# A cross-network tower on one core: far products per tile, two of four layer-0 tiles in three fp32r passes, sums and a product moved within the step

### What does this kernel compute?

```python
x0 = inputs                  # [512, 32 fields, 32 dims]
prev = inputs
for W in (filter_0, filter_1):        # 1024 x 128, then 4096 x 128
    z = jnp.einsum('bhd,bmd->bhmd', x0, prev).reshape(b, h * m, d)
    cur = jax.nn.relu(jnp.einsum('bpd,pn->bnd', z, W[0]))
    prev = cur
    outs.append(cur)
result = jnp.sum(jnp.concatenate(outs, axis=1), axis=-1)
h = jnp.concatenate([result, dense_ctx], axis=1)
h = jnp.maximum(h @ W_top1 + b_top1, 0.0)
h = jnp.maximum(h @ W_top2 + b_top2, 0.0)
y = h @ W_top3
```

### What was edited?

The far product of a tile is formed once for its four strips (128 partitions: 4 column blocks of 32 fields, 512 columns), split into high and low halves, and spread to the layout of the far matmul by 12 DMA transfers; the first tile keeps the old way. From strip 3 on, layer-0 tiles 2 and 3 are multiplied into `ps0` while it is free, split into fp32r high (ScalarE) and low (VectorE) halves, and go through three fp32r matmuls each with the split weights, in place of one plain matmul. The product of tiles 0 and 1 of the strip after next moves from the head of a step to place 5 of the step before. The layer-1 sum (`add1`) moves from place 5 to 6, behind the layer-0 sum; `sum_dims0` from 3 to 4 and `sum_dims1` from 7 to 4 of the next step. The layer-0 matmuls move from slots 7, 8, 10, 11 to 9, 10, 11, 12. Turning x of the next tile moves one strip earlier, from bank `ps0` to `ps_four`.

```diff
-TILE_SLOTS = (7, 8, 10, 11)
+TILE_SLOTS = (9, 10, 11, 12)
+SPLIT_HIGH_SLOTS = (3, 7)
 FAR_SLOT = 13
-TURN_SLOT = 3
+TURN_SLOT = 7
+JOINT_HIGH_SLOT = 2
-FOUR_SLOT = 11
+FOUR_SLOT = 9
...
+            def spread_far(t):
+
+                sp.wait_ge(far_ready, far_count(t * PER_TILE))
+                sp.wait_ge(l0_done, t * PER_TILE)
+                for copy in range(FAR_DMAS):
+                    for e in range(BLOCKS):
+                        sp.dma_start(far[copy * FIELDS:(copy + 1) * FIELDS, :, e * P:(e + 1) * P].bitcast(F32),
+                                     joint[e * FIELDS:(e + 1) * FIELDS, copy // 2].bitcast(F32)
+                                     .rearrange("p (k c) -> p k c", c=P),
+                                     ).then_inc(far_spread, DMA)
...
+            def split_high(a, t):
+
+                act.wait_ge(l0_done, a)
+                act.wait_ge(z_ready, PIECES * a + 2 + t)
+                nc.scalar.copy(z_hi[:, t], ps0[:]).then_inc(z_hi_ready, 1)
...
                 else:
-                    tiles = near[piece // 2]
-                    nc.vector.tensor_tensor(z[:, tiles], x_shift[:, s, tiles],
-                                            ps_four[:].unsqueeze(1).to_broadcast([P, ST // 2, COLS]),
+                    t = WHOLE + piece - 1
+                    if a >= PLAIN_STRIPS:
+                        if piece == 1:
+                            dve.wait_ge(acc0_done, a)
+                        else:
+                            dve.wait_ge(z_lo_ready, SPLIT * (a - PLAIN_STRIPS) + 1)
+                    nc.vector.tensor_tensor(z[:, t] if a < PLAIN_STRIPS else ps0[:], x_shift[:, s, t], ps_four[:],
                                             ALU.mult).then_inc(z_ready, 1)
+
+            def split_low(a, t):
+                dve.wait_ge(z_hi_ready, SPLIT * (a - PLAIN_STRIPS) + t + 1)
+                nc.vector.scalar_tensor_tensor(out=z_lo[:, t], in0=ps0[:], scalar=1.0, in1=z_hi[:, t].bitcast(F32),
+                                               op0=ALU.mult, op1=ALU.subtract).then_inc(z_lo_ready, 1)
...
+            def joint_product(t):
+
+                dve.wait_ge(joint_in, t * JOINT_DMAS * DMA)
+                dve.wait_ge(far_ready, far_count(t * PER_TILE - 1))
+                nc.vector.tensor_tensor(z_far[:], x_far[:, 0], x_far[:, 1], ALU.mult).then_inc(z_far_ready, 1)
...
                     if a + 2 < STRIPS:
-                        if m < PIECES:
-                            product(a + 2, m)
-                        if m == 4:
+                        if m == 0 and a + 2 < PLAIN_STRIPS:
+                            product(a + 2, 0)
+                        if m == 0 and a + 2 >= PLAIN_STRIPS:
+                            product(a + 2, 1)
+                        if m == 1 and a + 2 < PER_TILE:
+                            far_product(a + 2)
+                        if m == 1 and a + 2 >= PER_TILE and (a + 2) % PER_TILE == 0:
+                            joint_low((a + 2) // PER_TILE)
+                        if m == 1 and a + 2 >= PLAIN_STRIPS:
+                            split_low(a + 2, 0)
+                        if m == 2 and a + 2 < PLAIN_STRIPS:
+                            product(a + 2, 1)
+                        if m == 2:
+                            product(a + 2, 2)
+                        if m == 3 and a + 2 >= PLAIN_STRIPS:
+                            split_low(a + 2, 1)
+                        if m == 4 and a + 2 < PER_TILE:
                             far_low(a + 2)
                         if m == 6:
                             take_cur0(a + 2)
                             add(acc0, acc0_done, a + 2, ps0[:])
-                    if m == 3 and a >= 1 and (a + 2) % PER_TILE == 0:
+                    if m == 5 and PLAIN_STRIPS <= a + 3 < STRIPS:
+                        product(a + 3, 0)
+                    if m == 4 and a >= 1 and (a + 2) % PER_TILE == 0:
                         sum_dims0((a + 2) // PER_TILE - 1)
-                    if m == (5 if a < STRIPS - 1 else 2) and a >= 1:
+                    if m == (6 if a < STRIPS - 1 else 2) and a >= 1:
                         add1(a - 1)
...
-                    if m == 7 and a >= 1 and a % PER_TILE == 0:
+                    if m == 6 and PER_TILE <= a + 3 < STRIPS and (a + 3) % PER_TILE == 0:
+                        joint_product((a + 3) // PER_TILE)
+                    if m == 4 and a > PER_TILE and a % PER_TILE == 1:
                         sum_dims1(a // PER_TILE - 1)
...
             def layer1(a, t):
-                pe.wait_ge(z_ready, PIECES * a + (1, 1, 3, 3)[t])
+                if a >= PLAIN_STRIPS:
+                    if t == 0:
+                        pe.wait_ge(z_lo_ready, SPLIT * (a - PLAIN_STRIPS + 1))
...
-                nc.tensor.matmul(ps0[:], w0[:, t, :], z[:, 1 + t, :], start=(t == 0), stop=False)
+                if a < PLAIN_STRIPS or t < WHOLE:
+                    nc.tensor.matmul(ps0[:], w0[:, t, :], z[:, t, :], start=(t == 0), stop=False)
+                else:
+                    n = t - WHOLE
+                    nc.tensor.matmul(ps0[:], w0_lo[:, n], z_hi[:, n], start=False, stop=False)
+                    nc.tensor.matmul(ps0[:], w0_hi[:, n], z_hi[:, n], start=False, stop=False)
+                    nc.tensor.matmul(ps0[:], w0_hi[:, n], z_lo[:, n], start=False, stop=False)
```

More of the change, by code:

```diff
@@ L51 @@
 ST = 4
-FAR = 0
 QUAD = 4
@@ L67 @@
 PIECES = 3
+WHOLE = 2
+SPLIT = ST - WHOLE
+PLAIN_STRIPS = 3
 W1_PARTS = 4
@@ L122, in build_cin_tower @@
         w1_lo = sb("w1_lo", [P, FIELDS * MAPS], F32R)
-        x_shift = sb("x_shift", [P, 2, 1 + ST, COLS])
+        x_shift = sb("x_shift", [P, 2, ST, COLS])
+        x_far = sb("x_far", [P, 2, COLS])
         x_four = sb("x_four", [P, 2, COLS])
-        z = sb("z", [P, 1 + ST, COLS])
-        far = sb("far", [3 * FIELDS, COLS], F32R)
+        z = sb("z", [P, ST, COLS])
+        z_hi = sb("z_hi", [P, SPLIT, COLS], F32R)
+        z_lo = sb("z_lo", [P, SPLIT, COLS], F32R)
+        w0_hi = sb("w0_hi", [P, SPLIT, MAPS], F32R)
+        w0_lo = sb("w0_lo", [P, SPLIT, MAPS], F32R)
+        z_far = sb("z_far", [P, COLS])
+        joint = sb("joint", [P, 2, COLS], F32R)
+        far = sb("far", [FAR_ROWS, PER_TILE, COLS], F32R)
         cur0_hi = sb("cur0_hi", [P, CUR, COLS], F32R)
@@ L144, in build_cin_tower @@
         bt2 = sb("bt2", [P, M2])
-        h1 = sb("h1", [P, M1, B])
-        h2 = sb("h2", [P, M2, B])
-        y_sb = sb("y_sb", [1, B])
+        h1 = x_shift[:, 0, 0:M1]
+        h2 = x_shift[:, 1, 0:M2]
+        y_sb = x_four[0:1, 0]
         ps0 = psum("ps0", [P, COLS])
@@ L154, in build_cin_tower @@
         w1_raw = scaled[:, 1].rearrange("p q b n -> p (q b n)")
-        far_whole = z[0:3 * FIELDS, FAR, :]
         DONE = (TILES - 1) * ROWS
@@ L185, in build_cin_tower @@
         z_ready = sem("z_ready")
+        far_in = [sem(f"far_in{s}") for s in range(2)]
+        joint_in = sem("joint_in")
+        z_far_ready = sem("z_far_ready")
+        w0_split_high = sem("w0_split_high")
+        w0_split = sem("w0_split")
+        z_hi_ready = sem("z_hi_ready")
+        z_lo_ready = sem("z_lo_ready")
         far_hi_ready = sem("far_hi_ready")
         far_ready = sem("far_ready")
+        far_spread = sem("far_spread")
         l0_done = sem("l0_done")
@@ L209, in build_cin_tower @@
         FOUR_DMAS = SHIFTS // ST
-        SHIFT_DMAS = SHIFTS // ST + FAR_ROWS // FIELDS
+        SHIFT_DMAS = SHIFTS // ST
+        FAR_DMAS = FAR_ROWS // FIELDS
+        JOINT_DMAS = 2 * BLOCKS
+        SPREAD_DMAS = FAR_DMAS * BLOCKS
         STORE_DMAS = FOLD + 1
@@ L233, in turned_in, with far_count @@
         def turned_in(a):
-            t, k = divmod(a + PER_TILE - 1, PER_TILE)
+            t, k = divmod(a + PER_TILE, PER_TILE)
             return t if k == 0 and 0 < t < TILES else None
+        def far_count(a):
+            return a + 1 if a < PER_TILE else PER_TILE + a // PER_TILE
         def turn_bank(first, last):
-            return act_sums[:, 0] if (first, last) == (0, 1) else ps0[:]
+            return act_sums[:, 0] if (first, last) == (0, 1) else ps0[:] if first else ps_four[:]
         block = ctx.enter_context(nc.Block())
@@ L296, in load_near @@
                     rows = slice(sq * FIELDS, (sq + 1) * FIELDS)
-                    sp.dma_start(x_shift[rows, a % 2, 1:].rearrange("p t c -> p (t c)"),
+                    sp.dma_start(x_shift[rows, a % 2].rearrange("p t c -> p (t c)"),
                                  bass.AP(at.tensor, at.offset + ST * sq * COLS,
@@ L312, in load_shift, with load_joint @@
                 load_near(a)
[L313 to L317, removed]
+                if a < PER_TILE:
+                    if a >= 2:
+                        sp.wait_ge(z_far_ready, a - 1)
+                    for copy in range(FAR_DMAS):
+                        rows = slice(copy * FIELDS, (copy + 1) * FIELDS)
+                        sp.dma_start(x_far[rows, s],
```

(130 more changed lines are left out.)

### What does the profiler show before the change?

One profiled execution on the slowest core, in us unless ns is written; L12 is line 12 of the kernel. 1 busy time (PEld: TensorE's weight loads), 2 busy tenths in 40 slices (PEclk: granted clock), 3 DMA queues, 4 the chain that ended last, 5 costly groups with the idle time before them and its releaser, 6 DMA issues.

```text
span 889.5 us, 13353 instructions
## 1 busy us (share of the span) xinstructions
PE 854.1 (96%) x3482; PEld 648.2 (73%) x3482; DVE 749.0 (84%) x2296; ACT 658.0 (74%) x2200; POOL 721.7 (81%) x452
## 2 busy tenths in 40 slices
PE   0699999999999999999999999999999999999998
PEld 0267777777777777777777777777777777777874
DVE  0457898898988999888998989888989889899883
ACT  2187778777877788777878778777888778777752
POOL 6779988988888888888888888888887767777770
DMA  8770632016330442206330253305411063300000
GB/s 186 158 160 4 154 74 60 15 23 138 71 72 3 98 96 42 68 4 157 70 72 3 49 111 72 72 4 124 98 41 36 11 143 69 69 1 1 1 1 0
DMA packets 41521, 58.51 MB, mean 66 GB/s; under 512 B 22148, under 2 KB 29668, under 8 KB 37349
## 3 DMA queue, kind: packets, MB, share of 16 engines
q1 hardware_dynamic: 36869, 55.07, 27.1%
q0 software_dynamic: 4096, 2.11, 1.9%
q10 hardware_dynamic: 480, 0.49, 0.2%
HBM read 54.49 MB, written 3.15 MB: 65 GB/s over the span
## 4 chain that ended last, share of the span: by engine, by line
PE 94%; POOL 2%; DMA 1%; ACT 1%; issue 1%; DVE 0%; ACTq 0%; SPq 0%
PE vec_sums L671 13%; PE vec_sums L672 13%; PE vec_sums L673 13%; PE act_sums L671 13%; PE act_sums L673 13%; PE act_sums L672 13%; PE ps L661 12%; POOL emb L248 2%; PE ps L665 1%; PE vec_sums L775 1%; DMA x_shift<-x_rows 1%; ACT scaled L415 0%; PE ps L654 0%; DMA emb<-table,ids_sb 0%; DMA bases_sb<-bases 0%
## 5 line engine op out<-in xcount | busy, mean ns | idle before, releaser
L415 ACT ACTIVATE scaled<-act_sums,xs 128x128 f32<-128x128 f32 x2048 | 585.0, 369 | 170.8 <-PE act_sums L673 170.1
L587 DVE SCALAR_TENSOR_TENSOR cur<-vec_sums,xs,cur 128x128 f32<-128x128 f32 x1920 | 522.7, 341 | 38.3 <-PE vec_sums L673 36.7
L260 POOL TENSOR_TENSOR scaled<-scaled 128x1024 f32<-128x1024 f32 x192 | 461.0, 2401 | 96.1 <-ACT scaled L415 90.5
L671 PE MATMUL vec_sums<-w_lo,cur_hi 128*128 128x512 f32 x512 | 251.2, 491 | 0.3 <-DVE cur L587 0.3
L671 PE MATMUL act_sums<-w_lo,cur_hi 128*128 128x512 f32 x512 | 201.5, 394 | 2.9 <-DVE cur_lo L534 1.5
L672 PE MATMUL vec_sums<-w_hi,cur_hi 128*128 128x512 f32 x512 | 200.3, 391 | 0.0
L673 PE MATMUL vec_sums<-w_hi,cur_lo 128*128 128x512 f32 x512 | 200.1, 391 | 0.0
L673 PE MATMUL act_sums<-w_hi,cur_lo 128*128 128x512 f32 x512 | 199.8, 390 | 0.0
L672 PE MATMUL act_sums<-w_hi,cur_hi 128*128 128x512 f32 x512 | 199.5, 390 | 0.0
L248 POOL DMA_INDIRECT emb<-table,ids_sb x128 | 122.9, 960 | 34.7 <-issue 25.3
L661 PE MATMUL ps<-z,w 128*128 128x512 f32 x256 | 130.4, 592 | 2.0 <-DVE z L521 2.0
(11 more groups left out here) (69 smaller groups left out, 310.7 us busy)
## 6 DMA issues: line engine op xcount, KB each, us to landing
x_shift<-x_rows SPq DMA_DIRECT2D x128, 256.0 KB, 5.0
x_four<-x_rows SPq DMA_DIRECT2D x124, 64.0 KB, 2.0
x_shift<-x_rows SPq DMA_DIRECT2D x93, 64.0 KB, 5.2
x_rows<-xt SPq DMA_DIRECT2D x21, 128.0 KB, 2.2
emb<-table,ids_sb POOLq DMA_INDIRECT x128, 2.5
scaled<-w SPq DMA_DIRECT2D x4, 512.0 KB, 6.6
wt<-W_top SPq DMA_DIRECT2D x2, 512.0 KB, 6.0
x_rows<-xt SPq DMA_DIRECT2D x3, 96.0 KB, 2.1
```

The costliest lines, as they stand in the source:

```text
L260: nc.gpsimd.tensor_tensor(total, total, halves[:, n], ALU.add).then_inc(part_added, 1)
L415: last = nc.scalar.activation(scaled[:, p % 2, q, e % 2, i * MAPS:(i + 1) * MAPS], act_sums[:, j % ACT_BANKS, i * MAPS:(i + 1) * MAPS], AC ...
L587: nc.vector.scalar_tensor_tensor(out=cur1[:, c % 2, e, :], in0=vec_sums[:, unit % VEC_BANKS, i * MAPS:(i + 1) * MAPS], scalar=factor(c, QU ...
L671: nc.tensor.matmul(bank, hi, w1_lo[:, maps], start=True, stop=False)
```

### How long did it take before?

| what | value |
|---|---|
| time, median of 3 runs (lowest, highest) | 891.11 us (890.47, 891.63) |
| the profiled execution: its time, its span | 891.34 us, 889.5 us |
| TensorE matmul busy | 854.1 us, 96% of the span |
| VectorE busy | 749.0 us, 84% |
| GpSimd busy | 721.7 us, 81% |
| ScalarE busy | 658.0 us, 74% |
| share of TensorE in the chain that ended last | 94%, of which the plain layer-0 matmuls 12% |
| mean granted clock of TensorE | 1.000 |

### What was predicted before the run?

TensorE, whose chain holds 94% of the span, was taken as the bound. Terms -10.3 + 22 x 0.5 + 7 x 1.7 = +12.6 us, cut by a third to +8, gave 899 us, range 882 to 908.

### Did it help?

Run time went up by 8.5%.

The changed kernel takes 967.25 us (four runs, 966.22 to 968.72) against 890.85 us before: the ratio is 1.0855, 95% interval 1.0841 to 1.0868. That is 76 us slower, where 8 us were forecast. The profiled execution has a span of 966.9 us and a mean granted TensorE clock of 0.984, where it was 1.000 before.

The account below looks back on a forecast made before the run.

Parts of the forecast that it names:

- the lag the forecast counted on: VectorE's step end and slot 9: work running late makes TensorE wait, counted as 0.5 us in each of 22 strips.
- Three fp32r passes save about 0.18 us on each plain tile: Two layer-0 tiles in each of 29 strips: 0.69 us in place of about 0.86, giving back 10.3 us.
- The layer-1 sum, 0.85 us, goes behind the acc0 sum: VectorE's step after slot 13: 0.85 us put into 0.5 us of slack, so TensorE waits some 0.35 us every strip.
- The lag costs another 0.1 to 0.2 us: Slot 9: the first layer-0 tile waits for the second low half, another 0.1 to 0.2 us.
- Seven tiles lose 1.7 us each: Joint product (0.8 us) and joint subtraction (about 1 us) find no slack: some 1.7 us in each of seven tiles.
- VectorE is not busier in sum: VectorE in most strips: loses a 0.95 us subtraction and 0.6 us product, gains two subtractions of some 0.6 us.
- 881 us if VectorE works off its lag: Strongest way to the other side: lag gone before each bank is wanted, only passes count, 881 us; chance of faster 0.27.

### Why was the prediction wrong?

The forecast was 899 us, 882 to 908, against a measured 967.25 us; only the direction was right, and that by luck in part: with GpSimd's adds cut short, so that the lag the forecast counted on was all that was left, the kernel took 891.4 us against 891.1 before. **Main cause: the layer-1 sum, an operation with SBUF operands only, was moved behind the layer-0 sum, where a 2.40 us GpSimd add on SBUF has begun 0.03 us earlier; it waits the add out and takes 2.7 us on average instead of 0.88, and TensorE, whose next bank hangs on the operations behind it, stands still for 2.0 to 2.3 us in 28 of the 32 strips.** Moving that sum alone, in the kernel before, took 971.5 us; putting it back alone, in the changed kernel, took 907.7 us; and with it left in place but GpSimd's adds cut to a few columns it took 726 ns and the kernel 891.4 us.

The Trainium skill, "SBUF — State Buffer", section "SBUF: two separate sides", says that VectorE and GpSimd share one pair of SBUF ports, a lock that whoever starts first keeps for the whole instruction, and that a VectorE operation with two SBUF inputs (against a GpSimd operation that reads SBUF), or in a two-port fast mode, asks for it. The traces agree: an operation issued 0.03 us behind a 2.40 us add ended 0.55 us after it in place of 0.68 us after its own start, and the same operation with one input from PSUM took 673 to 682 ns in every run.

Point by point:

- "Three fp32r passes save about 0.18 us on each plain tile, 10.3 us in all." Right in mechanism, a little small: with the sum back in its old place and the joint product moved ahead, an ordinary strip is 0.40 us shorter than before (25.16 against 25.56), 29 of them 11.6 us. The sum had a small slip: 0.86 less 0.69 is 0.17 a tile, which makes 9.9.
- "The layer-1 sum, 0.85 us, goes behind the acc0 sum, which has 0.5 us of slack, so TensorE waits some 0.35 us a strip." This is the step that failed. The place was read rightly, the size of the term was not: I carried over the mean duration from the old place, without asking what GpSimd does at the new moment. At the new one the sum takes 2.65 to 2.9 us. TensorE's waits came to 60.4 us in place of about 10. Without GpSimd the term would have been smaller than I put it: with GpSimd's adds cut short the sum took 0.73 us in its new place and the strip grew by 0.12, as the slack to the matmul is a little wider than the 0.5 us read to its weight load.
- The warning was in the trace of before. A duration that depends only on the operands does not spread, and this one did:

```profile
L544 DVE SCALAR_TENSOR_TENSOR acc<-ps,acc x24: 680/681/682, 60.0 to 830.4; 128x512 f32<-128x512 f32 x24
L544 DVE SCALAR_TENSOR_TENSOR acc<-cur,acc x23: 683/781/1677, 132.2 to 863.1; 128x512 f32<-128x512 f32 x23
```

  These are min/median/max ns of the two sums in the kernel before: with a PSUM input 680 to 682, from SBUF alone 683 to 1677. And GpSimd's timeline of before shows an add starting right where the sum was to go, ahead of the chain operation at 420.22, which did not mind as it reads PSUM:

```profile
420.19 2.41 POOL L260 TENSOR_TENSOR scaled<-scaled 128x1024 f32<-128x1024 f32 x1 [0.48 <-ACT scaled L415]
```

- The granted clock was not in the sum at all. It fell to 0.50 after 8 of the 29 halts, which cost 10 us by the lengths of their strips, and once in the head. With those halts gone it was 1.000, or 0.998 where it still fell in the head.
- "The lag costs another 0.1 to 0.2 us at the first layer-0 tile." Too much for ordinary strips: the 0.12 us just named are for both waits together (25.28 us a strip against 25.16), where I had counted 0.5.
- "Seven tiles lose 1.7 us each to the joint product and the joint subtraction." Too much, though near: a strip with both took 28.76 us in the changed kernel against 27.46 (both without a fall of the clock), so 1.3, of which 0.33 is a longer halt and 0.97 the later part. The subtraction's duration was sized well at 1041 ns, but by a mean that holds a wait as well: with GpSimd's adds cut short it takes 675. The joint product took 677 ns in the changed kernel, since it starts as the add ends, but once the sum ahead of it was gone it met the add and took 2915 ns, which halted TensorE for 2.0 us in seven strips: 907.7 us with it last, 889.1 us with it ahead of the cur0 subtraction.
- "VectorE is not busier in sum." Right of the work, not of the busy time, which holds waits: 740.8 us with GpSimd's adds cut short and 813.2 in the changed kernel, against 749.0 before.
- The head was left out: it is 2.9 us longer, as a copy on ScalarE waits 2.1 us for the third product of a strip and TensorE then stands still for 2.0; some 1.5 of the 2.9 are a fall of the clock behind that.
- "881 us if VectorE works off its lag." That bound was too low by the head and the joint subtractions: with both SBUF-only operations out of the add's way the kernel took 889.1 us.

The whole, by the lengths of strips: -11.6 for the passes, +68.7 for 29 halts, +10 for the clock outside the head, +6.8 for the joint subtractions (7 x 0.97) and +2.9 for the head make +76.8 of the 77.4 us between the profiled spans (966.9 and 889.5). A halt costs more than its idle time, which the profile counts from the modelled end of the matmul before: an ordinary one of 2.00 us makes its strip 2.30 us longer, 27.46 against 25.16. So 60 us of idle time are 68.7 us of length.

### What carries over to other kernels?

Before a VectorE operation is moved, look at what GpSimd does at the new moment: in these runs a sum or a product whose tensors all lie in SBUF waited for a GpSimd add that was running (not for a gather), and its duration in the profile, not its idle time, held the wait. A spread between min and max where the operands are the same is the sign. Such operations belong where GpSimd gathers or idles, or beside work with slack; where the order near a bottleneck's next buffer is tight, put an operation with a PSUM input last. And fixing one collision can hand it to the neighbour, so read every such operation in the place again.

### What did the hardware show?

- Not every operation on SBUF waited. `scalar_tensor_tensor` and `tensor_tensor` with two SBUF inputs did (2.91 us against 0.68), and so did `tensor_scalar` with one float32 SBUF input (2.65 us against 0.42 with the sum ahead of the others in place 6; from PSUM it takes 0.68). `tensor_reduce` from SBUF stayed at a mean of 1.05 to 1.07 us in every run with the adds whole, and took 1.04 with them cut short. This one, from the run with the sum put back alone, lies inside a GpSimd add:

```profile
446.05 1.06 DVE L651 TENSOR_REDUCE pooled<-acc 128x64 f32<-128x512 f32 x1
...
442.47 4.92 POOL L285 TENSOR_TENSOR scaled<-scaled 128x1024 f32<-128x1024 f32 x2
```

- It goes the other way too. In the run with the sum back and the joint product ahead, a joint subtraction, issued at 428.66 behind an add, held up GpSimd's next one: 1.63 us where it otherwise takes 1.30.

```profile
428.66 1.13 DVE L630 SCALAR_TENSOR_TENSOR joint<-z_far,joint 128x512 fp32r<-128x512 f32 x1
...
426.83 2.40 POOL L285 TENSOR_TENSOR scaled<-scaled 128x1024 f32<-128x1024 f32 x1 [0.29 <-ACT scaled L469]
429.31 1.63 POOL L288 TENSOR_TENSOR scaled<-scaled 128x512 f32<-128x512 f32 x1
```

- A halt of 2.0 us in a TensorE that is otherwise always busy was followed by a stretch at half clock in some strips of the changed kernel (granted clock 0.50 from 488 to 490 us); other halts as long were not. What decides between them is open.
